# Expert layers with W2 stationary in rounded float32 and sums kept in PSUM; a chunk stage that takes its variance by head

**Profile.** One profiled execution on the slowest core, in us unless ns is written; L12 is line 12 of the kernel. 1 busy time (PEld: TensorE's weight loads), 2 busy tenths in 40 slices (PEclk: granted clock), 3 DMA queues, 4 the chain that ended last, 5 costly groups with the idle time before them and its releaser, 6 DMA issues. The chain is left out here.

```text
span 1525.6 us, 30695 instructions
## 1 busy us (share of the span) xinstructions
PE 1330.3 (87%) x10890; PEld 1033.2 (68%) x10890; DVE 830.8 (54%) x2112; ACT 667.3 (44%) x1391; POOL 330.8 (22%) x334
## 2 busy tenths in 40 slices
PE   3784598588999996799999999999999987999997
PEld 3632455276999994466766676666677666899996
DVE  4636568666333335466666666666666656333333
ACT  2434243253444442255555555555555553344443
POOL 2235433032111110422222222222222202011110
PEclk9987689696999997699999999999999997999999
DMA  4000000000000000000000000000000000000001
GB/s 136 1 1 0 0 2 2 1 1 14 22 21 21 21 21 7 4 3 2 9 1 7 0 7 0 7 0 7 0 7 0 3 1 15 15 21 21 21 21 35
DMA packets 14127, 18.10 MB, mean 12 GB/s; under 512 B 2032, under 2 KB 8560, under 8 KB 13936
## 3 DMA queue, kind: packets, MB, share of 16 engines
q1 hardware_dynamic: 14064, 17.27, 3.8%
HBM read 16.22 MB, written 1.05 MB: 11 GB/s over the span
## 5 line engine op out<-in xcount | busy, mean ns | idle before, releaser
L1188 ACT ACTIVATE layer_prob<-layer_score,layer_neg_max 128x1024 f32<-128x1024 f32 (+7 forms) x256 | 189.3, 742 | 279.2 <-DVE layer_neg_max L1248 162.8
L1456 ACT ACTIVATE layer_hidden<-layer_up,layer_weights 128x512 f32<-128x512 f32 x272 | 185.6, 688 | 241.4 <-PE layer_up L1395 241.1
L1538 DVE SCALAR_TENSOR_TENSOR layer_acc<-layer_down,layer_gates,layer_acc 128x128 f32<-128x128 f32 x512 | 144.2, 344 | 257.9 <-PE layer_down L1401 257.9
L1401 PEld LDWEIGHTS layer_down<-layer_weights,layer_hidden 128*128 128x128 f32 x2176 | 266.4, 193 | 19.2 <-issue 7.5
L1401 PE MATMUL layer_down<-layer_weights,layer_hidden 128*128 128x128 f32 x2176 | 268.1, 277 | 7.1 <-DVE layer_acc L1523 6.7
L1097 PE MATMUL layer_turned<-ident,layer_prob 128*128 128x128 f32 x1152 | 177.1, 281 | 19.5 <-ACT layer_probT L1170 18.6
L1034 POOL TENSOR_TENSOR layer_by_sin<-layer_by_sin,rope 128x512 f32<-128x512 f32 x64 | 81.4, 1272 | 468.4 <-DVE layer_by_sin L1232 468.4
L1097 PEld LDWEIGHTS layer_turned<-ident,layer_prob 128*128 128x128 f32 x1152 | 125.6, 141 | 81.1 <-issue 34.1
L1165 DVE COPY layer_probT<-layer_turned 128x384 f32<-128x384 f32 (+1 forms) x192 | 93.3, 486 | 159.0 <-PE layer_turned L1097 158.0
L1115 PE MATMUL layer_out<-layer_probT,layer_v 128*64 128x128 f32 x2304 | 154.0, 278 | 12.1 <-ACT layer_probT L1170 7.8
L1078 PE MATMUL layer_score<-layer_k,layer_q 64*128 64x512 f32 (+3 forms) x768 | 162.0, 527 | 1.9 <-ACT layer_prob L1188 1.9
(11 more groups left out here) (205 smaller groups left out, 1894.5 us busy)
## 6 DMA issues: line engine op xcount, KB each, us to landing
layer_weights<-in_experts SPq DMA_DIRECT2D x34, 257.0 KB, 2.7
rope<-in_rope SPq DMA_DIRECT2D x1, 2048.0 KB, 8.2
layer_w_in<-in_attn_in SPq DMA_DIRECT2D x8, 128.0 KB, 2.0
out<-x SPq DMA_DIRECT2D x1, 1024.0 KB, 5.1
layer_w_in<-in_attn_in SPq DMA_DIRECT2D x8, 64.0 KB, 1.7
layer_w_out<-in_attn_out SPq DMA_DIRECT2D x8, 64.0 KB, 1.7
maa_w<-in_maa_w SPq DMA_DIRECT2D x1, 320.0 KB, 7.8
mix_w<-in_mix_w SPq DMA_DIRECT2D x1, 320.0 KB, 7.8
```

The lines of the kernel that those rows point to most:

```text
L1188: act.activation(prob[:, n % NPROB, head, 0:P * (i + 1)], score[:, at:at + P * (i + 1)], ACT.Exp, bias=neg_max[:, n, head:head + 1], accum ...
L1401: mm = pe.matmul(down[:, k % 2, P * j:P * j + P], hidden[:, k % 2, m, P * j:P * j + P], weights[:, parity, W2 + P * m:W2 + P * m + P], sta ...
L1456: act.activation(hidden[:, k % 2, m, :], up[:, k % 2, m, :], ACT.Gelu, bias=weights[:, parity, m:m + 1]).then_inc(gelu_done, 1)
L1538: add = dve.scalar_tensor_tensor(out=acc[:, t, :], in0=down[:, k % 2, P * j:P * j + P], scalar=gates[:, bass.ds(i * 2 + (1 + c // NC), 1), t],
```

**Starting point.**

- median of 3 runs: 1526.69 us (1523.39 to 1528.87)
- the profiled execution: own time, span: 1527.39 us, 1525.6 us
- mean granted TensorE clock of the profiled execution: 0.933
- busy: TensorE, VectorE, ScalarE, GpSimd: 1330.3, 830.8, 667.3, 330.8 us
- first and last up product of an expert layer start: 357.7 and 1511.6 us

**Reference program.**

```
# end of the decay attention: 16 heads of 8 features
mu, var = mean and variance of y over the 8 features of each head
yn = (y - mu) * rsqrt(var + eps) * ln_w + ln_b
x  = x + (yn * g) @ W_o.T

# expert layer, n = layernorm(x): 2 shared experts (halves of a 512 wide one) and 15 routed ones, 256 wide
h[e]   = gelu(n @ W1[e] + b1[e])
out[e] = h[e] @ W2[e] + b2[e]
p      = softmax(n @ gW + gb);  gate = p where p is among the 3 largest of the token, else 0
x      = x + 0.5 * (sum of shared out + sum of gate[e] * out[e] + n)
```

**Modification.** Chunk stage: the variance is formed with tokens on partitions, so that it has 16 columns, one for each head, for each tile of 128 tokens (64 columns a chunk instead of 512). Root and reciprocal work on 64 columns; ScalarE then repeats each value eight times, and TensorE turns the result back by four matmuls with the identity. VectorE spreads the first two forward q.

Expert layers: W2 is stationary, split into high and low parts by GpSimd together with W1. The hidden values are split too: VectorE multiplies them by the gate (for the routed experts), ScalarE rounds them to the high part, and VectorE subtracts to get the low part. The down product is then three matmuls on rounded operands for each half, and its result, features on partitions, is summed over all experts in four PSUM banks. Gates, as rows over tokens, are written to DRAM and read back broadcast over the partitions, one row for each expert. Work goes by units of half a chunk (8 for each expert), each engine some units behind the one before. The making of the gates is spread over the first units, and the sum is transposed at the end.

```diff
+        def spread_q(eng, t, way):
+
+            q = (a.qf, a.qb)[way][:, P * t:P * t + P]
+            return eng.tensor_tensor(per_head[:, t % 2, way, :, :], q.unsqueeze(1).to_broadcast([P, HQ, P]),
+                                     s.head_of[:, :].unsqueeze(2).to_broadcast([P, HQ, P]), ALU.mult)
...
-            pool.memset(v_per_head[:, :, :], 0.0).then_inc(zeroed, 1)
-            pool.memset(eps[:, :], EPS).then_inc(zeroed, 1)
-            pool.wait_ge(zeroed, 2)
             for t in range(NT):
                 if t >= 2:
                     pool.wait_ge(rest_done, 2 * (t - 1))
-                for way, q in ((BWD, a.qb), (FWD, a.qf)):
-                    pool.tensor_tensor(per_head[:, t % 2, way, :, :],
-                                       q[:, P * t:P * t + P].unsqueeze(1).to_broadcast([P, HQ, P]),
-                                       s.head_of[:, :].unsqueeze(2).to_broadcast([P, HQ, P]), ALU.mult).then_inc(q_spread, 1)
+                spread_q(pool, t, BWD).then_inc(q_spread[BWD], 1)
+                if t >= BY_DVE:
+                    spread_q(pool, t, FWD).then_inc(q_spread[FWD], 1)
+                if t == 0:
+                    pool.memset(eps[:, :], EPS).then_inc(zeroed, 1)
+                    pool.memset(v_per_head[:, :, :], 0.0).then_inc(zeroed, 1)
+                    pool.wait_ge(zeroed, 2)
...
-                    pe.matmul(moment[:, :], s.head_mean[:, :], square[:, :], start=True, stop=True).then_inc(var_done, 1)
+                    for j in range(TPC):
+                        mm = pe.matmul(moment[:, H * j:H * j + H], square[:, P * j:P * j + P], s.head_mean[:, ::K],
+                                       start=True, stop=True)
+                    mm.then_inc(var_done, 1)
+                c = chunk_at(n, SPREAD)
+                if c >= 0:
+                    pe.wait_ge(widened, c + 1)
+                    for j in range(TPC):
+                        mm = pe.matmul(moment[:, P * j:P * j + P], rstd_wide[:, j, :], s.ident[:, :], start=True, stop=True)
+                    mm.then_inc(rstd_spread, 1)
...
-                    act.activation(std[:, :], moment[:, :], ACT.Sqrt, bias=eps[:, :]).then_inc(std_done, 1)
+                    act.activation(std[:, :], moment[:, 0:TPC * H], ACT.Sqrt, bias=eps[:, :]).then_inc(std_done, 1)
+                    act.wait_ge(inverted, c + 1)
+                    act.activation(free(rstd_wide[:, :, :]).rearrange("p (h k) -> p h k", k=K),
+                                   rstd[:, :].unsqueeze(2).to_broadcast([P, TPC * H, K]), ACT.Copy).then_inc(widened, 1)
...
-            def invert(c, pieces):
-                dve.wait_ge(std_done, c + 1)
-                for j in pieces:
-                    dve.reciprocal(rstd[:, P * j:P * j + P], std[:, P * j:P * j + P]).then_inc(inverted, 1)
-
+            for t in range(BY_DVE):
+                spread_q(dve, t, FWD).then_inc(q_spread[FIRST], 1)
             for n in range(END):
                 c = chunk_at(n, INVERT)
                 if c >= 0:
-                    invert(c, (0, 1))
+                    dve.wait_ge(std_done, c + 1)
+                    dve.reciprocal(rstd[:, :], std[:, :]).then_inc(inverted, 1)
                 c = chunk_at(n, GATE)
                 if c >= 0:
                     yc, at = y[:, c % 2, :], slice(512 * c, 512 * c + 512)
-                    dve.wait_ge(inverted, TPC * (c + 1))
-                    dve.scalar_tensor_tensor(out=yc, in0=yc, scalar=s.maa[:, 7:8], in1=rstd[:, :],
+                    dve.wait_ge(rstd_spread, c + 1)
+                    dve.scalar_tensor_tensor(out=yc, in0=yc, scalar=s.maa[:, 7:8], in1=moment[:, :],
...
@@ expert_ffn_phase @@
+    UNITS = 2 * NC
+    GATE_LAG, HI_LAG, LO_LAG, DOWN_LAG = 1, 2, 3, 6
+    RING, WIDE = 4, 8
+    TURN_AT = 12
+    UNROLLED = 3
+    COMPARISONS = [(e, later) for e in range(R) for later in (False, True) if (e < R - 1 if later else e > 0)]
+    PAIRS = (E - UNROLLED - 2) // 2
...
+        h, gated = sb("h", [P, RING, 512]), sb("gated", [P, RING, 512])
+        h_hi, h_lo = sb("h_hi", [P, WIDE, 512], F32R), sb("h_lo", [P, WIDE, 512], F32R)
+        gate = sb("gate", [P, 2, NT * P])
...
+        up = ps("up", [P, RING, 512])
+        acc = ps("acc", [P, NC, 512])
...
+        def all_experts(eng, expert):
+
+            for e in range(UNROLLED):
+                expert(e, e * UNITS, e % 2)
+            with eng.Fori(0, PAIRS) as i:
+                expert(i * 2 + UNROLLED, i * (2 * UNITS) + UNROLLED * UNITS, 1)
+                expert(i * 2 + (UNROLLED + 1), i * (2 * UNITS) + (UNROLLED + 1) * UNITS, 0)
+            for e in (E - 2, E - 1):
+                expert(e, e * UNITS, e % 2)
...
+        def lagging(e, u, lag):
+
+            if u >= lag:
+                return e, u - lag
+            return (e - 1, u - lag + UNITS) if not known(e) or e > 0 else (None, None)
...
+            def next_w(e, parity):
+
+                sp.wait_ge(gelu_done, e * UNITS - UNITS)
+                sp.wait_ge(w_step, e * 2 - 2)
+                load_w(e, parity)
+
+            def next_g(e, parity):
+                sp.wait_ge(lo_done, e * UNITS - UNITS)
+                load_g(e, parity)
+
+            load_w(0, 0)
+            load_w(1, 1)
+            next_w(2, 0)
+            sp.wait_ge(turned_copied, NC)
+            sp.dma_start(gate_rows, gatesT[0:E, :]).then_inc(g_loaded[0], 16)
+            sp.wait_ge(g_loaded[0], 16)
+            load_g(2, 0)
+            load_g(3, 1)
+            next_w(3, 1)
+            with sp.Fori(0, PAIRS) as i:
+                for step in range(2):
+                    next_w(i * 2 + (4 + step), step)
+                    next_g(i * 2 + (4 + step), step)
+            next_w(E - 1, 0)
+            next_g(E - 1, 0)
...
+            def split(e, at, parity):
+
+                w = raw[:, parity, 2:ROW]
+                pool.wait_ge(w_loaded[parity], (e - parity) * 8 + 16)
+                if not known(e) or e >= 2:
+                    pool.wait_ge(down_done, at - UNITS)
+                pool.tensor_tensor(w_hi[:, parity, :], w, zeros[:, :], ALU.add).then_inc(w_step, 1)
+                pool.wait_ge(w_step, e * 2 + 1)
+                pool.tensor_tensor(w_lo[:, parity, :], w, w_hi[:, parity, :].bitcast(F32), ALU.subtract).then_inc(w_step, 1)
+
+            all_experts(pool, split)
...
-            def down_chunk(k, parity):
-                        mm = pe.matmul(down[:, k % 2, P * j:P * j + P], hidden[:, k % 2, m, P * j:P * j + P],
-                                       weights[:, parity, W2 + P * m:W2 + P * m + P], start=(m == 0), stop=(m == 1))
...
+            def go_up(e, at, u, parity):
+                k, cols = u // 2, slice(W1 + P * (u % 2), W1 + P * (u % 2) + P)
+                if u == 0:
+                    pe.wait_ge(w_step, e * 2 + 2)
+                if known(at):
+                    if at + u < NC * 2 and u % 2 == 0:
+                        pe.wait_ge(n_split, k + 1)
+                    if at + u == RING - 1:
+                        pe.wait_ge(gate_step, 1)
+                    if TURN_AT <= at + u < TURN_AT + RING:
+                        pe.wait_ge(turned_copied, at + u - TURN_AT + 1)
+                    elif at + u >= RING:
+                        pe.wait_ge(gelu_done, at + u - RING + 1)
+                else:
+                    pe.wait_ge(gelu_done, at + (u - RING + 1))
+                slot = up[:, u % RING, :]
+                pe.matmul(slot, w_hi[:, parity, cols], n_hi[:, k, :], start=True, stop=False)
+                pe.matmul(slot, w_hi[:, parity, cols], n_lo[:, k, :], start=False, stop=False)
+                pe.matmul(slot, w_lo[:, parity, cols], n_hi[:, k, :], start=False, stop=True).then_inc(up_done, 1)
+
+            def go_down(e, at, u, parity):
+                k, cols = u // 2, slice(W2 + P * (u % 2), W2 + P * (u % 2) + P)
+                pe.wait_ge(lo_done, at + (u + 1))
+                first = known(e) and e == 0 and u % 2 == 0
+                pe.matmul(acc[:, k, :], w_hi[:, parity, cols], h_hi[:, u, :], start=first, stop=False, skip_group_check=True)
+                pe.matmul(acc[:, k, :], w_hi[:, parity, cols], h_lo[:, u, :], start=False, stop=False, skip_group_check=True)
+                pe.matmul(acc[:, k, :], w_lo[:, parity, cols], h_hi[:, u, :], start=False, stop=(u % 2 == 1),
+                          skip_group_check=True).then_inc(down_done, 1)
...
+            def turn_gates():
+                pe.wait_ge(gate_step, ADDED + 2)
+                pe.wait_ge(zeroed, 4)
+                for g in range(NC):
+                    pe.wait_ge(gelu_done, TURN_AT - RING + g + 1)
+                    for j in range(TPC):
+                        turn = pe.transpose(up[0:E, g, P * j:P * j + P], gates[:, :, TPC * g + j], s.ident[:, :])
+                    turn.then_inc(turned_done, 1)
+
+            def add_bias():
+                for g in range(NC):
```

(113 more changed lines are left out.)

217 lines of the change are left out of this document (78 added, 139 removed).

**After the run.** Change in run time: -1.6%.

| | before | after |
|---|---|---|
| median | 1525.04 us (1522.53 to 1528.87), timed beside the kernel after | 1500.88 us (1498.48 to 1502.84), 4 runs |
| ratio to before, 95% interval | 1 | 0.9839 [0.9811, 0.9866] |
| profiled execution: own time, span | 1527.39, 1525.6 us | 1500.32, 1498.5 us |
| mean granted TensorE clock | 0.933 | 0.939 |
| busy: TensorE, VectorE, ScalarE, GpSimd | 1330.3, 830.8, 667.3, 330.8 us | 1278.7, 1052.2, 813.7, 393.0 us |

The change makes the kernel 24 us faster by the medians, 27.1 us between the two profiled spans. The forecast was 39 us. The trace says where the 27 us lie.

A forecast was written before the change was run, and what follows sets the result against it. TensorE was taken to set the time in the expert stages, with VectorE and ScalarE just fitting beside it. Sum: 49 - 13 + 3 = 39 us gained, so 1488 us, range 1468 to 1515 us.

The forecast's parts named there:

- The matmuls: Expert stages, TensorE: six rounded down matmuls a chunk, 11.14 us an expert instead of 12.68, 49 us less in all.
- The split's wait: Change of experts: GpSimd's doubled split, 2.8 us an operation against 2.78 us, makes TensorE wait 0.4 us an expert, 13 us.
- The strongest way to the other side: GpSimd and VectorE slow each other, split takes 5.6 us, TensorE waits 2.8 us for 32 experts: 1565 us; slower 0.11.
- The start of a layer: Router comparisons move behind the matmuls; transposes, bias product and gates' way through memory are added; counted as zero.
- The chunk stage: Sixteen reciprocals of 0.90 us shrink to four small ones, little of it on the path: 3 us gained.

**Why the prediction was right about the sign, and 15 us off in the gain.**

The change made the kernel 24 us faster (1500.88 us, ratio 0.9839 with an interval of 0.9811 to 0.9866); 39 us had been forecast (1488 us). Main cause of the gain: rounded matmuls in the down product shorten TensorE's work for an expert from 12.68 to 10.88 us, 1.80 x 34 = 61 us over 17 experts in two layers, and the chunk stage becomes 13 us shorter. Main cause of what is missing of it: GpSimd's split of the weights, twice as wide, holds up both TensorE and VectorE, so that from the fifth expert on an expert takes 12.00 us and not 10.88; with the split cut to 16 of its 512 columns the layers are 29 us shorter in the trace. Second cause: the start of the expert layers, where the first four experts take as long as before (62.6 and 62.1 us, against 62.9 and 63.0). What the trace shows adds up: 61 us less, 1.12 x 24 = 27 us given back at the changes of experts from the fifth on, and 21 us at the start and end of the two layers; that leaves the 13 us by which they became shorter. The chances were set too boldly: "faster" got 0.85 and "same" 0.04, beside a range that reached to 1515 us, less than 1% below the kernel before.

**The matmuls: right.** The prediction took 48 matmuls of 0.232 us for an expert, 11.14 us. With a split of only 16 columns an expert takes 10.88 us, 0.227 us for each matmul. It multiplied by 16 experts a layer where there are 17. Both slips went against the change: 49 us forecast, 61 us by the paces measured.

**The split's wait: the step that failed.** The prediction gave GpSimd 2.8 us, twice its old time for twice the width, against a gap of 2.78 us in which it must be done, and allowed 0.4 us of wait for each expert, 13 us; its own two numbers give 0.02 us, so the 0.4 had no working. With the split cut to 16 columns the kernel takes 1468.46 us (0.9606, interval 0.958 to 0.9632): by the ratios the split costs 36 us, give or take 6, and by the expert layers of the two traces 29 us, not 13. With the whole split written to tiles that nobody reads, so that TensorE does not wait, it takes 1486.1 us (0.9717, interval 0.9688 to 0.9746): 19 us are the wait itself, 17 us are VectorE, kept back by GpSimd's work (each give or take 6; 16 and 13 us by the traces).

The durations had been read rightly, but in a kernel where VectorE had time to spare. After the change VectorE has 16 passes for an expert; undisturbed they start 0.60 us apart, 9.6 us of the 10.88 that TensorE needs, so 1.3 us are to spare. Each of the two parts of the split makes one pass take 1.58 us, in every second expert up to 1.78 us, instead of 0.68, together 1.8 or 2.1 us: VectorE falls 0.5 or 0.8 us behind for an expert, some 16 us over the 24 experts from the fifth on. That is near the 17 us measured, and in that run an expert did lose 0.68 us. TensorE, which needs VectorE's low parts, falls behind with it.

The strongest way to the other side had named this mechanism, GpSimd and VectorE slowing each other, but priced it at 2.8 us an expert, 90 us in all. The split took 3.06 to 3.44 us where 5.6 was feared, and an expert lost 1.12 us. The mechanism was right and belonged into the sum; its size was between the two.

How they share can be read from one change of experts. A VectorE pass and a part of the split start together at 1398.33 us; the pass takes its usual 0.69 us, to 1399.02. The part ends at 1399.97, 0.95 us later; the next pass, begun at 1398.94, ends at 1400.52, 0.55 us after that; the second part at 1401.47, 0.95 us on; the pass behind it at 1402.02, 0.55 us on. The ends alternate as if only one of the two worked at a time, each holding the other off for its whole operation. The Trainium skill states this in "SBUF — State Buffer", section "SBUF: two separate sides": the port pair that VectorE and GpSimd share is a lock held for an entire instruction, and a VectorE operation with two inputs in SBUF takes it against a GpSimd operation that reads SBUF. This trace agrees, with 1.58 us instead of 0.68. It does not promise that the two take turns: with the split off TensorE's path, one part of it lay for 16.03 us under a row of VectorE passes that started 0.60 us apart.

**The start of a layer: counted as zero, and it is not.** The prediction set the comparisons, which move behind the matmuls, against the transposes, the bias product and the gates' way through DRAM, and let them cancel. Without comparisons and ranks, and with the first gate rows loaded from an input, the kernel takes 1478.47 us (0.9681, interval 0.9662 to 0.9701): the chain costs 24 us, give or take 5, 12 for each layer. Its links can be read in the first expert layer (timeline after):

```profile
367.06 0.57 DVE L1606 SCALAR_TENSOR_TENSOR layer_gates<-layer_rank,layer_prob 128x240 f32<-128x240 f32 x1
...
367.68 3.47 PE L1489 MATMUL layer_up<-ident,layer_gates 128*17 128x128 f32 x16 [5.47 <-DVE layer_gates L1606]
...
371.80 0.32 SPq L1416 DMA_DIRECT2D layer_gate_rows<-layer_gatesT  x1
...
378.45 0.83 SPq L1399 DMA_DIRECT2D layer_gate<-layer_gate_rows  x2
...
383.10 0.69 DVE L1575 TENSOR_TENSOR layer_gated<-layer_h,layer_gate 128x512 f32<-128x512 f32 x1 [5.17 <-DMA layer_gate<-layer_gate_rows]
```

TensorE stands 5.5 us until the gates are made, transposes them, and the first routed expert's products begin only when they have been to DRAM and back, 16 us after the gates. The gates themselves are ready 367.6 - 337.5 = 30.1 us after the layer's start, since the comparisons stand between VectorE's other passes; before it was 371.6 - 350.9 = 20.7 us, and VectorE could use them at once. TensorE then had one wait of 3.3 us for VectorE's sum behind them. The comparisons took time before, too, so that the 24 us of the chain are more than what was added: the starts and ends of the two layers are 21 us longer than the shorter matmuls alone would have left them.

**The chunk stage: taken for 3 us, and worth 13.** The prediction saw sixteen reciprocals of 0.90 us shrink to four small ones (0.55 us, as measured) and held them to be mostly off the path. The trace shows 1.5 us gained up to the first score, some 6 us over the three chunks that are worked on between the scores, and 5.2 us in the tail behind the last score (27.2 to 22.0 us), where four reciprocals, 3.4 us in a row, had nothing to hide behind (timeline before):

```profile
290.83 3.39 DVE L822 RECIPROCAL layer_chunk_rstd<-layer_chunk_std 128x128 f32<-128x128 f32 x4 [3.55 <-ACT layer_chunk_std L807]
```

VectorE also copies the scores that TensorE waits for, and that wait became shorter (9.2 to 6.5 us in the copies' line), and so did TensorE's wait for the gated rows of a chunk (8.3 to 2.1 us). VectorE was thus on the path for more of the stage than was assumed; how the 6 us divide was only read from the trace and not tried. This error of 10 us offset nearly half of the missing 23 us in the expert layers (36 forecast, 13 measured): with 3 us from the chunk stage the time would have been about 1511 us. That the total came as near as it did is luck in this part.

**The parts add up, but only where TensorE's code lies well.** The chunk change alone took 1534.33 us (1.0059, interval 1.0039 to 1.0079), slower than before: its gain was there, the attention began 14.5 us earlier, but the attention, with unchanged code, took 21.5 us longer (695.9 against 674.4 us). With 200 idle waits ahead of TensorE's chunk program the attention took 672.7 us again. The expert change alone, with the same shift, gave 14.2 us by the trace, beside the chunk stage's 13.0.

What stays open: how the 21 us at the start and end of the layers divide over the links of the gates' chain; whether splitting on ScalarE, or an order in which the gates are made earlier, would win the 36 or the 24 us back. Neither was tried. Why the shared port goes in turns in one place and to VectorE alone in another was not found either.

**What to carry to other kernels.**

When a change fills an engine to the brim (here VectorE, 9.6 of 10.88 us for an expert), price every other engine that can hold it up, and not only its own passes: durations read where it had slack no longer hold. Look at the start and end of a repeated stage as carefully as at its steady state; a round trip that is hidden in the loop stands in full where the loop has not begun. When half of a change is timed by itself, compare the stages that it doesn't touch first: if one of them has moved, the time of the half is not the half's.

**What the runs showed of the hardware.**

- VectorE and GpSimd held each other off for whole operations: a VectorE pass over 128x512 took 1.58 to 1.78 us instead of 0.68, a part of the split 1.4 to 1.8 us where the shortest took 1.09. With VectorE's passes starting every 0.60 us, single GpSimd operations over 128x512 took 14.6 to 16.0 us, while others in the same run took 1.4.
- The same attention code took 672.7 to 695.9 us, depending on where it stood in TensorE's program. In the long case the instruction queue moved 84 packets (1.38 MB) instead of 39 or 40 (0.64 to 0.66 MB), and TensorE idled 13.2 us for "issue" ahead of one group of matmuls, where the kernel before has no such wait. The Trainium skill tells of it in "Runtime: NRT & Kernel Launch", section "Instruction fetch mechanics": instructions come in blocks, and a taken branch to a block that is not held at the moment has to fetch it first. The trace agrees in kind: of the packets 63 fall into the long attention, 18 and 19 into the two short ones; that the attention's loop just fits in one place and just not in the other was inferred, not shown.
- 200 waits of TensorE on a condition already met were not free: they delayed the first score by 6.7 to 9.8 us, in part hidden behind a wait of 10.0 us.
